# A graph layer whose row gathers are put into groups of four, each group landed before the next is issued

## The chip, the cores and the metric
One core of a Trainium2 chip runs the kernel. The metric is the device time of one launch in microseconds (us); lower is better. TensorE, VectorE (DVE), ScalarE (ACT), GpSimd (POOL) and SyncE (SP) run beside each other and meet at semaphores; SP and POOL start transfers on the core's 16 DMA engines.

## The reference
One layer of a graph network on 12,500 nodes with 128 features and 200,000 edges, sorted by destination:

```python
h = jnp.maximum(_layernorm(x, axis=-1), 0.0)
Qv = h @ W_Q.T ; Ku = h @ W_K.T
score = einsum('md,md->m', Qv[dst], Ku[src]) / sqrt(128) * exp(-edge_dt)
# for each destination: keep its 16 best edges, softmax over them -> alpha
msgs = h[src_s] @ W_msg.T
agg = segment_sum(alpha[:, None] * msgs, dst_s)
out = x + relu(h @ W_self.T + agg)
```
`h[src]` is a gather of 200,000 rows of 512 bytes in no order: that gather is what the change is about.

## The kernel before
The normalised rows h are first written to a table in HBM (`H_table`). Then the kernel works through B = 100 batches of NB = 125 destination nodes. The edges of a batch stand in up to T = 18 tiles of 128 edges. For each tile, one indirect DMA issued by POOL fetches 128 rows of 512 bytes (64 KB) into a row buffer `Et[b % 7]`, one row per partition (`gather`, L593, which the profile counts at L595). The first three batches gather raw rows of x and normalise them in place; all later ones gather from `H_table`. There are NE = 7 row buffers, so a batch's gathers may begin when batch b-7 has been used up (`PM.wait(eng, b - NE, "agg3")`).

**The loop of POOL (L608 to L642).** Tiles 16 and 17 come first, each in a run-time `If` on the batch's edge count; then tiles 1 to 15 in order (tile 0 is copied by ACT from the last tile of the batch before, L1068; only batch 0 gathers it). After the loop two values are loaded to work out the next batch's edge count. Tile t signals `s_gp[t % 8]`, except tiles 1, 16 and 17, which signal `s_g`. `landed(eng, b, t)` makes an engine wait until tile t of batch b is wholly in the buffer. In the kernel before POOL itself calls it only for the tile issued some seven or eight gathers earlier (AHEAD = 8, L624 to L629). At tile 5 it also waits for every `s_g` gather so far (L631) and then releases `s_er`, for which DVE waits before it reads a batch.

**Who reads the rows.** DVE multiplies the rows by the queries that TensorE has put into PSUM, in five pieces (`scores`, L834): tiles 0-3, 4-7, 8-11, 12-13 and 14-17; each first waits until its tiles have landed. It then reduces (L839), splits and spreads the scores (L846 to L863), picks the best 16 of the batch before (`choose`, L873 to L904), weighs them (L908 to L917), and builds the node masks of batch b+2 (L807). ACT scales the masks (L1085) and TensorE sums the weighted rows (`aggregate`, L1212). 

**The queue of SP (L557 to L566).** For each batch it issues, in order: three small loads of edge data (`meta`, L498), a block of h (L510), `spread` (L505: 576 KB of edge destinations, the same 4.5 KB on each of 128 partitions), a block of x (L515) and the store of a finished batch (L519). `spread` is issued when DVE has made the masks of the batch before it.

Of the kernel before, what the change touches and what calls it, by code (L numbers as in the profile page):

```python
# [26 lines left out]
def gnn_kernel(nc, x, src, dst, ew, w_self, w_msg, w_q, w_k, out):  # L27
# [23 lines left out]
    SURE = 16  # L51
# [15 lines left out]
    with ctx:  # L67
# [202 lines left out]
        def landed(eng, b, t):  # L270
            if b >= 0:
                k = t % AHEAD
                eng.wait_ge(s_gp[k], 16 * ((1 if k < 2 else 2) * b + t // AHEAD + (0 if k == 1 else 1)))
# [302 lines left out]
        @block.gpsimd  # L576
        def _(eng):
            small = dict(allow_small_or_imprecise_dtypes=True)
            IO.mark(eng.iota(iota[:, :], pattern=[[1, 128]], base=0, channel_multiplier=0, **small), "iota")
            IO.mark(eng.iota(pidx[:, :], pattern=[[0, 1]], base=0, channel_multiplier=1, **small), "pidx")  # L580
            IO.mark(eng.iota(boff[:, :], pattern=[[NB, B]], base=0, channel_multiplier=0, **small), "boff")
            IO.mark(eng.iota(boffp[:, :], pattern=[[NB, B]], base=0, channel_multiplier=1, **small), "boffp")
            IO.mark(eng.iota(thr[:, :], pattern=[[0, 1]], base=0, channel_multiplier=NB, **small), "thr")
            IO.mark(eng.iota(eid, pattern=[[1, RUN]], base=0, channel_multiplier=RUN, **small), "eid")
            IO.mark(eng.iota(cmask[:, :], pattern=[[-1, NR]], base=0, channel_multiplier=1, **small), "cmask")
            IO.mark(eng.iota(pad[:, :], pattern=[[0, CAP]], base=0, channel_multiplier=-1, **small), "pad")
            IO.mark(eng.iota(pad16[:, :], pattern=[[0, CAP]], base=-1, channel_multiplier=0, **small), "pad16")
            VS.wait(eng, "wini")
            eng.indirect_dma_start(out=wrun, out_offset=None, in_=dst2,
                                   in_offset=bass.IndirectOffsetOnAxis(ap=wini[:, 0:1], axis=0)).then_inc(s_run, 16)  # L590
            VS.wait(eng, "zero")

            def gather(b, t, signal):  # L593
                q = b % NE
                return eng.indirect_dma_start(  # L595
                    out=Et[q][:, t * 128:(t + 1) * 128], out_offset=None, in_=x if b < RAW else H,
                    in_offset=bass.IndirectOffsetOnAxis(ap=idx[b % NI][:, t:t + 1], axis=0)).then_inc(signal, 16)

            total = eng.alloc_register("total")
            eng.reg_mov(total, 0)  # L600

            def edges_of(b):
                r0 = eng.value_load(alrow[0:1, b:b + 1], min_val=0, max_val=M)
                r1 = eng.value_load(alrow[0:1, b + 1:b + 2], min_val=0, max_val=M)
                return eng.snap(r1 - r0, min_val=0, max_val=M)

            n = None
            for b in range(B):  # L608
                VA.wait(eng, b, "idx")
                PM.wait(eng, b - NE, "agg3")  # L610
                if b == 2:
                    AS.wait(eng, "zero1")
                if b == RAW:
                    eng.wait_ge(s_ht, 16 * nht)
                    AS.wait(eng, "zero2")
                AC.wait(eng, b - NE, "cp")
                if b > 0:
                    for t in range(SURE, T):
                        with eng.If(n > (t - 1) * 128):
                            gather(b, t, s_g)  # L620
                            eng.reg_add(total, total, 16)
                eng.reg_add(total, total, 16)
                for t in range(1 if b else 0, SURE):
                    if t in (AHEAD, AHEAD + 1) and b > 0:  # L624
                        landed(eng, b - 1, t)
                    elif t >= AHEAD and t != AHEAD + 1:
                        landed(eng, b, t - AHEAD)
                    elif t < AHEAD and t != 1:
                        landed(eng, b - 1, t + AHEAD)  # L629
                    if t == 5 and b > 0:  # L630
                        eng.wait_ge(s_g, total)  # L631
                        eng.sem_inc(s_er, 1 if b > 1 else 2)
                    gather(b, t, s_g if t == 1 else s_gp[t % AHEAD])
                if b == 0:
                    VS.wait(eng, "cp")
                    n = edges_of(0)
                    for t in range(SURE, T):
                        with eng.If(n > (t - 1) * 128):
                            gather(b, t, s_g)
                            eng.reg_add(total, total, 16)  # L640
                if b + 1 < B:
                    n = edges_of(b + 1)  # L642
            walk, general = relay(eng, "Pool")
            walk(FLAGS)
            general()
# [663 lines left out]
```

## Time and profile before

| | us |
|---|---|
| median of 3 runs | 2059.93 (2058.58 to 2061.06) |
| the profiled execution | 2056.62 |
| its span, first to last instruction | 2054.8 |
| POOL busy | 1492.1 |
| DVE busy | 1478.5 |
| TensorE busy (matmul) | 1400.2 |
| ACT busy | 1048.6 |

The profile comes from one execution. A busy time counts only the time inside instructions of an engine; what lies between two of them stands apart, as idle time with the event that ended it ("issue" where the profile shows no event). In rows of the timeline the columns are start, duration, engine, line, operation, output and input, count, and in brackets the idle time before it.

### The profile page before, as it was taken

The numbers are of one execution on the slowest core, as the hardware profiler recorded it, in microseconds if no ns is written. First come the engines' busy times: TensorE is split into PE (matmuls) and PEld (weight loads), VectorE is DVE, ScalarE is ACT, GpSimd is POOL, SyncE is SP. The second block draws the span as 40 slices with busy tenths as digits, with TensorE's granted clock in tenths as the row PEclk, the third lists the DMA queues.
The fourth block names the chain that finished last, engine by engine and source line by source line (L and its number), as shares of the span: only waits on it lengthen the run. The fifth ranks groups of instructions, "written<-read, shape, count | busy, mean of one in ns | idle before, by whom it ended". The sixth has DMA issues, their size and how long they took to land. (4 is left out here: it accounts for less than half of the span.)

```text
span 2054.8 us, 46867 instructions
## 1 busy us (share of the span) xinstructions
PE 1400.2 (68%) x15213; PEld 1299.1 (63%) x15214; DVE 1478.5 (72%) x4992; ACT 1048.6 (51%) x3259; POOL 1492.1 (73%) x1579
## 2 busy tenths in 40 slices
PE   0048888877767767767677767777776777767765
PEld 0037778767667656666667666666665666656654
DVE  5558888877777776767777767777676676776764
ACT  2656656654545545545455454554554545545543
POOL 5467777777777777777777777777777777777771
PEclk9977888898888998988888797888889878888987
DMA  7643333333333333333333333333333333333320
GB/s 222 214 128 98 103 101 103 103 99 101 90 97 101 91 95 100 88 98 100 86 101 89 97 102 86 102 90 97 100 90 97 91 96 100 94 92 101 99 59 22
DMA packets 115830, 206.56 MB, mean 101 GB/s; under 512 B 31660, under 2 KB 75090, under 8 KB 114044
## 3 DMA queue, kind: packets, MB, share of 16 engines
q0 software_dynamic: 50192, 103.42, 19.2%
q1 hardware_dynamic: 64763, 97.27, 14.7%
q8 instruction: 121, 1.98, 0.4%
q10 hardware_dynamic: 626, 2.84, 0.4%
q14 instruction: 128, 1.05, 0.2%
HBM read 186.96 MB, written 16.44 MB: 99 GB/s over the span
## 5 line engine op out<-in xcount | busy, mean ns | idle before, releaser
L595 POOL DMA_INDIRECT X<-H_table,idx x660 | 626.3, 949 | 216.7 <-issue 212.7
L1085 ACT ACTIVATE X<-OT,w 128x125 f32<-128x125 bf16 x1792 | 530.0, 386 | 41.0 <-DVE w L917 41.0
L595 POOL DMA_INDIRECT E<-H_table,idx x437 | 414.4, 948 | 134.7 <-issue 133.5
L1058 ACT ACTIVATE OT<-pT 128x512 bf16<-128x512 f32 (+1 forms) x500 | 274.4, 549 | 433.1 <-PE pT L1187 417.3
L595 POOL DMA_INDIRECT Z<-H_table,idx x420 | 398.2, 948 | 128.5 <-issue 127.5
L1187 PE MATMUL pT<-identb,O 125*128 125x128 bf16 x1800 | 205.2, 238 | 264.1 <-DVE X L834 227.6
L1187 PEld LDWEIGHTS pT<-identb,O 125*128 125x128 bf16 x1800 | 132.4, 106 | 310.9 <-issue 244.4
L1176 PE MATMUL pG<-G,O 125*128 125x128 bf16 x3600 | 299.8, 243 | 0.0
L839 DVE TENSOR_REDUCE s<-X 128x8 f32<-128x1024 f32 x200 | 268.6, 1343 | 0.0
L1176 PEld LDWEIGHTS pG<-G,O 125*128 125x128 bf16 x3600 | 261.5, 111 | 0.1
L1219 PE MATMUL pS<-Dm,OT 128*128 128x145 bf16 x1800 | 213.2, 303 | 1.4 <-DVE Dm L863 1.4
L1219 PEld LDWEIGHTS pS<-Dm,OT 128*128 128x128 bf16 x1800 | 194.9, 137 | 1.4 <-DVE Dm L863 1.4
L1212 PE MATMUL pU<-X 128*128 128x125 f32 x1512 | 191.9, 285 | 5.3 <-ACT X L1085 5.2
L1212 PEld LDWEIGHTS pU<-X 128*128 128x128 f32 x1512 | 183.0, 200 | 10.5 <-issue 6.7
L1200 PE MATMUL pAW<-V,O 125*128 125x9 bf16 x1800 | 60.8, 168 | 138.7 <-DVE V L904 138.7
L1176 PE MATMUL pS<-G,O 125*128 125x128 bf16 x600 | 71.5, 279 | 116.7 <-DVE Dm L863 116.7
L1200 PEld LDWEIGHTS pAW<-V,O 125*128 125x128 bf16 x1800 | 51.8, 96 | 155.9 <-DVE V L904 155.9
L1212 PE MATMUL pU<-X,E 128*128 128x125 f32 x1080 | 137.5, 288 | 3.7 <-ACT X L1085 2.3
L1212 PEld LDWEIGHTS pU<-X,E 128*128 128x128 f32 x1080 | 132.1, 202 | 6.3 <-issue 3.4
L1176 PEld LDWEIGHTS pS<-G,O 125*128 125x128 bf16 x600 | 48.1, 123 | 134.2 <-DVE Dm L863 134.2
L1212 PE MATMUL pU<-X,Z 128*128 128x125 f32 x1008 | 125.9, 284 | 2.0 <-ACT X L1085 2.0
L1212 PEld LDWEIGHTS pU<-X,Z 128*128 128x128 f32 x1008 | 120.9, 199 | 4.1 <-issue 2.6
(195 smaller groups left out, 2386.6 us busy)
## 6 DMA issues: line engine op xcount, KB each, us to landing
rawi<-D_table SPq DMA_DIRECT2D x50, 576.0 KB
ewt<-D_table SPq DMA_DIRECT2D x50, 576.0 KB
X<-H_table,idx POOLq DMA_INDIRECT x660
E<-H_table,idx POOLq DMA_INDIRECT x437
Z<-H_table,idx POOLq DMA_INDIRECT x420
hb<-H_table SPq DMA_DIRECT2D x100, 62.5 KB
xb<-in_x SPq DMA_DIRECT2D x100, 62.5 KB
out<-ob SPq DMA_DIRECT2D x100, 62.5 KB
```

What stands on the lines that cost most here:

```text
L595: return eng.indirect_dma_start(out=Et[q][:, t * 128:(t + 1) * 128], out_offset=None, in_=x if b < RAW else H, in_offset=bass.IndirectOffs ...
L839: yield VM.mark(eng.tensor_reduce(s[:, t:t + n], junk[:, t * 128:(t + n) * 128].rearrange("p (t d) -> p t d", d=128), AX.X, ALU.add), b, f ...
L1058: AT.mark(eng.activation(OT[b % 3][:, q0[g]:q0[g] + GQ[g], :].rearrange("p t n -> p (t n)"), pT[:, 0:GQ[g] * 128], ACT.Copy), b, f"T{g}")
L1085: last = eng.activation(weighted(c)[:, t * 128:t * 128 + NB], OT[c % 3][:, t, 0:NB], ACT.Copy, scale=w[:, t:t + 1])
L1176: last = eng.matmul(gx(g)[:, k * 128:(k + 1) * 128], lhsT=O[b % 3][0:NB, t * 128:(t + 1) * 128], rhs=G3[b % 2][0:NB, i, :], start=(i == 0) ...
L1187: last = eng.matmul(pT[:, k * 128:(k + 1) * 128], lhsT=O[b % 3][0:NB, t * 128:(t + 1) * 128], rhs=identb[0:NB, :], start=True, stop=True)
L1200: last = eng.matmul(pW[:, t, :, :].rearrange("p i v -> p (i v)"), lhsT=O[b % 3][0:NB, t * 128:(t + 1) * 128], rhs=V3[0:NB, :, :].rearrange ...
L1212: last = eng.matmul(pU[:, 0:NB], lhsT=Et[d % NE][:, t * 128:(t + 1) * 128], rhs=weighted(d)[:, t * 128:t * 128 + NB], start=(t == 0), stop ...
L1219: last = eng.matmul(pS[:, 0:3 * SLOT + 1], lhsT=OT[b % 3][:, t, :], rhs=Dm[:, t, 0:3 * SLOT + 1], start=(t == 0), stop=(t == T - 1))
```

## The change
POOL waits in four more places of each batch. Before tiles 5, 9 and 13 it waits until the up to four tiles before (2 to 4, 5 to 8, 9 to 12) have landed, and at the head of a batch until tiles 13, 14 and 15 of the batch before have landed. The gathers, their order, their buffers and their semaphores stay as they are. Nothing else in the kernel differs.

```diff
@@ -607,6 +607,8 @@
             n = None
             for b in range(B):
                 VA.wait(eng, b, "idx")
+                for k in range(13, SURE):
+                    landed(eng, b - 1, k)
                 PM.wait(eng, b - NE, "agg3")
                 if b == 2:
                     AS.wait(eng, "zero1")
@@ -627,6 +629,9 @@
                         landed(eng, b, t - AHEAD)
                     elif t < AHEAD and t != 1:
                         landed(eng, b - 1, t + AHEAD)
+                    if t in (5, 9, 13):
+                        for k in range(max(2, t - 4), t):
+                            landed(eng, b, k)
                     if t == 5 and b > 0:
                         eng.wait_ge(s_g, total)
                         eng.sem_inc(s_er, 1 if b > 1 else 2)
```

## Rows read from the trace of the kernel before

**Rows 1.** The page's busy times: us, share of the span, instructions.
```profile
PE 1400.2 (68%) x15213; PEld 1299.1 (63%) x15214; DVE 1478.5 (72%) x4992; ACT 1048.6 (51%) x3259; POOL 1492.1 (73%) x1579
```

**Rows 2.** Groups of instructions, POOL: count, busy, mean ns, idle before by releaser.
```profile
L595 POOL DMA_INDIRECT X<-H_table,idx x660 | 626.3, 949 | 216.7 <-issue 212.7 <-DMA X<-H_table,idx 3.7 <-PE pU L1212 0.3
L595 POOL DMA_INDIRECT E<-H_table,idx x437 | 414.4, 948 | 134.7 <-issue 133.5 <-DMA Z<-H_table,idx 0.9 <-PE pU L1212 0.3
L595 POOL DMA_INDIRECT Z<-H_table,idx x420 | 398.2, 948 | 128.5 <-issue 127.5 <-DMA Z<-H_table,idx 0.6 <-DMA X<-H_table,idx 0.3
```

**Rows 3.** Timeline of POOL: tiles 13 and 15, and the next batch's first gather.
```profile
1011.85 0.95 POOL L595 DMA_INDIRECT Z<-H_table,idx  x1 [0.30 <-issue]
...
1014.34 0.94 POOL L595 DMA_INDIRECT Z<-H_table,idx  x1 [0.30 <-issue]
1015.59 0.94 POOL L595 DMA_INDIRECT E<-H_table,idx  x1 [0.30 <-issue]
```

**Rows 4.** Timeline, batch 99: gathers of tiles 13 and 15, DVE's starts behind them.
```profile
2010.64 0.94 POOL L595 DMA_INDIRECT E<-H_table,idx  x1 [0.30 <-issue]
...
2013.14 0.94 POOL L595 DMA_INDIRECT E<-H_table,idx  x1 [0.30 <-issue]
2013.27 0.42 DVE L834 TENSOR_TENSOR X<-E,pS 128x256 f32<-128x256 f32 x1 [1.63 <-DMA E<-H_table,idx]
...
2016.53 0.69 DVE L834 TENSOR_TENSOR X<-E,pT 128x512 f32<-128x512 f32 x1 [2.76 <-issue]
```

**Rows 5.** Timeline of POOL: tiles 1 and 5 of batch 1, first gather of batch 3.
```profile
40.89 0.94 POOL L595 DMA_INDIRECT E<-in_x,idx  x1 [2.41 <-DVE D L735]
...
50.31 0.94 POOL L595 DMA_INDIRECT E<-in_x,idx  x1 [4.74 <-issue]
...
110.01 0.94 POOL L595 DMA_INDIRECT X<-H_table,idx  x1 [14.67 <-issue]
```

**Rows 6.** Timeline of POOL: tile 1 and a late tile 5.
```profile
955.70 0.94 POOL L595 DMA_INDIRECT X<-H_table,idx  x1 [0.30 <-issue]
...
961.73 0.94 POOL L595 DMA_INDIRECT X<-H_table,idx  x1 [1.35 <-issue]
```

**Rows 7.** Timeline of DVE: the pieces that wait for tiles 13 and 15.
```profile
1014.43 0.42 DVE L834 TENSOR_TENSOR X<-Z,pS 128x256 f32<-128x256 f32 x1 [0.97 <-DMA Z<-H_table,idx]
...
1018.55 0.69 DVE L834 TENSOR_TENSOR X<-Z,pT 128x512 f32<-128x512 f32 x1 [3.55 <-issue]
```

**Rows 8.** Timeline: the first of 46 waits for tile 13 and for tile 15.
```profile
442.51 0.95 POOL L595 DMA_INDIRECT X<-H_table,idx  x1 [0.31 <-issue]
...
445.01 0.94 POOL L595 DMA_INDIRECT X<-H_table,idx  x1 [0.30 <-issue]
...
445.59 0.42 DVE L834 TENSOR_TENSOR X<-X,pS 128x256 f32<-128x256 f32 x1 [1.12 <-DMA X<-H_table,idx]
...
449.61 0.69 DVE L834 TENSOR_TENSOR X<-X,pT 128x512 f32<-128x512 f32 x1 [3.44 <-issue]
```

**Rows 9.** Timeline: POOL behind DVE, twice, and the clearing by ACT.
```profile
16.05 0.14 DVE L683 CAST wini<-win 128x1 int32<-128x1 f32 x1
...
16.48 1.09 POOL L589 DMA_INDIRECT wrun<-in_dst,wini  x1 [9.06 <-DVE wini L683]
...
74.61 0.18 DVE L733 CAST idx<-pAW 128x18 int32<-128x18 f32 x1 [14.24 <-PE pAW L1160]
...
75.66 0.94 POOL L595 DMA_INDIRECT Z<-in_x,idx  x1 [11.92 <-DVE dec L734]
...
107.70 1.02 ACT L1005 ACTIVATE X<-zc 128x256 f32<-128x256 f32 x3 [5.73 <-DMA H_table<-X]
```

**Rows 10.** Timeline of SP: the 576 KB transfer of the batch of rows 3.
```profile
1014.51 0.36 SPq L505 DMA_DIRECT2D ewt<-D_table  x1
```

**Rows 11.** Stretches of half a microsecond: their length, TensorE's granted clock, DMA share, GB/s.
```profile
1016.50:1017.00 0.50, 1.00 1.04 396
...
2015.00:2015.50 0.50, 1.00 0.11 25
2015.50:2016.00 0.50, 1.00 0.00 0
```

## The prediction
> **What bounds the kernel now.** Busy time alone doesn't tell: POOL has 73%, DVE 72%, TensorE 68% [rows 1]. I went on to the groups of POOL. From 110 us on it issues 660 + 437 + 420 = 1517 gathers, of 0.95 us each, and nearly all the idle time before them (0.31 us each) is "issue": no event ended it [rows 2]. The timeline shows the same thing step by step: gathers start 1.25 us apart, from one batch into the next without a seam [rows 3]. First to last gather is 2013.14 - 110.01 = 1903 us [rows 4, 5], and 1516 steps of 1.255 us fill exactly that. So POOL's issue rate sets 1903 of 2055 us; only four steps in that stretch are longer than 1.5 us, by 2.5 us together (one of them in [rows 6]). What stands around it is a head of 110 us and a tail of 42 us. The other engines follow: DVE takes up a piece of the scores as soon as its tiles have landed [rows 7]. Whatever makes POOL wait between two gathers is therefore paid in full, once for each wait.
>
> **What the change adds.** No instruction with a busy time of its own; three waits inside a batch and one between batches. Each sits on the bounding engine, with all later gathers queued behind it, and DVE, ACT and TensorE wait for those. Waits that are already met are free: the kernel before has several ahead of each gather and still keeps 0.30 us. The new ones are not met, for they ask for the gather issued last.
>
> *The wait itself.* The step after a group is the time L from the start of its last gather until it is seen to have landed, plus POOL's restart, in place of 1.25 us. L is read where DVE stood idle for a tile. Tile 13: started 1011.85, DVE 1014.43, so 2.58 us [rows 3, 7]; 442.51 to 445.59 is 3.08 [rows 8]; 2010.64 to 2013.27 is 2.63 [rows 4]. Over the 46 batches in which tile 13 can be told by its buffer and DVE was idle before it, [rows 8] the first and [rows 4] the last, L runs from 2.55 to 4.63 with a median of 2.80. I take 2.80 for a gather that meets no large transfer.
>
> *The restart.* DVE ended L683 at 16.19 and POOL, which waited for it, started at 16.48: 0.29 us [rows 9]. DVE's own restart, some 0.02 us, is in L already, so 0.27. A wait within a batch costs 2.80 + 0.27 - 1.25 = 1.82 us, and three of them 5.5 us.
>
> *The wait between batches.* Behind it stand the two run-time branches for tiles 16 and 17, which now lie under the running gather. The nearest row is batch 2, whose indices were ready at 74.79 and whose first gather started at 75.66: 0.87 us [rows 9]. Batch 3 waited for a clearing by ACT that ended at 108.72 [rows 9] and began at 110.01 [rows 5], 1.29. I take 1.1 between them: 2.80 + 1.08 - 1.25 = 2.6 us.
>
> *The collision.* Once in a batch SP issues the 576 KB of `spread`; here at 1014.51, and some 2 us later the DMA engines are full, at 396 GB/s [rows 10, 11]. Tile 15, issued at 1014.34, was seen only at 1018.55: 4.21 us [rows 3, 7]; 445.01 to 449.61 is 4.60 [rows 8]. Of 46 such waits the median is 3.96. At worst a gather just behind it took until 961.73 - 0.29 = 961.44, or 5.7 us after 955.70 [rows 6]. `spread` hangs on DVE's masks, which will keep their place behind the last scores, so about one of the four waits will meet it: + 3.96 - 2.80 = 1.2 us.
>
> *Sum of a batch:* 5.5 + 2.6 + 1.2 = 9.3 us on 19.6. For 97 batches (3 to 99) that is 902 us. The bounds: L = 2.55 throughout, restarts of 0.27 and 0.85, and a collision that always falls between waits give 3 x 1.57 + 2.15 = 6.9, or 666 us; L = 3.39 throughout (the tail, below) and a collision worth 5.7 - 3.39 give 3 x 2.41 + 3.4 + 2.3 = 12.9, or 1255 us.
>
> *The head.* Batches 0 to 2 gather while the rows are loaded, and landing is slow there: tile 5 of batch 1, which waits for tile 1, started 9.4 us after it [rows 5]. Eleven waits are added. The loads thin out towards 110 us, so I take some 6 us, between this and the 2.8 of later. With 6 us each, batch 0 gets 3 x 5 us, batch 1 starts near 60 instead of 41 and ends near 92 instead of 63; the 11.9 us that batch 2 waited for its indices [rows 9] and 14.7 before batch 3 [rows 5] then swallow most, and batch 3 starts near 126 instead of 110. With 3 us each those two pauses swallow everything. So 0 to 35 us; I take 16.
>
> *The tail.* Its last gathers are counted; what follows is the same work, priced at nothing. Buffers: seven are there, gathers come later, so waits on batch b-7 stay met. DVE, 72% busy, gets a period of 28.9 us for some 14.8 us of work (1478.5 over 100 batches). If TensorE's granted clock changes with its longer pauses, that too lies beside POOL, and would have to cost 9 us a batch to show.
>
> Total: 2056.6 (the profiled execution) + 902 + 16 = **2975 us**, 45% more. The profiled execution lies 3.3 us under the median of 2059.9, which is small beside the rest. A measurement of this kernel can tell some 0.2%, 4 us.
>
> **A rule against the change.** The rows say that a landing takes 2.6 us or more from a start and lies wholly under the two gathers that follow. The Trainium skill (DMA: Bandwidth & Descriptors, Rules for kernel authors) asks for just that: issue early and wait on the semaphore late; the change does the reverse. The same page (Anatomy of one DMA) puts a transfer from POOL's queue at about 2.0 us plus bytes / 436e9: 2.15 us for 64 KB, an estimate, against 2.55 at least here. By it a wait inside a batch would cost 1.2 us, not 1.8, and the whole would end near 2720.
>
> **Rivals.**
> 1. *A group's last gather is seen sooner than DVE's starts tell.* In the tail the bytes of the gather of 2013.14 have moved by 2015.5, thinly at the end [rows 11], so I put it at 2.1 us after its start. If the semaphore stood then, the waits cost 3 x 1.12 + 1.9 + 1.2 = 6.5 us, and the time is 2057 + 630 + 16 = 2703. Against it: none of the 92 waits of DVE is under 2.5. 11%.
> 2. *A gather with none behind it is seen later.* Every last one of a group would be of that kind, and the trace has one: 2013.14, seen at 2016.53, 3.39 us with no `spread` in the way [rows 4], while its bytes had moved at least 1.0 us before [rows 11]. Then 3 x 2.41 + 3.2 + 1.2 = 11.7 us, 1135 in all: 3208. One row is thin, and 3.39 lies inside the spread of the others. 20%.
> 3. *Not slower.* The wait is met by the time that POOL could issue again. That needs L under 1.25 - 0.27 = 0.98 us, hardly more than the instruction itself; below it the four waits cost nothing and the time is 2057 us, and if an emptier ring also shortened the 0.30 us between gathers, as much as 0.3 x 1517 = 455 us less. But after the pause of 14.7 us, with nothing in flight, the steps are 1.25 us again. 1%.
> 4. *The waits don't bind*, because the counts asked for are reached by other gathers. Each semaphore is counted per tile and batch, so this needs an error in my reading: 2057 us. 1%.
>
> **How the numbers follow.** 67% for the sum, with its own range of 2800 to 3150 (7.5 to 11 us a batch). The range of 2740 to 3220 leaves out most of rival 1, half of rival 2, and rivals 3 and 4, together under 25%, and takes in the rest. Slower 98%; faster and the same 1% each.
>
> **What would show it.** POOL's steps would be 1.25 us within a group and near 3.1 behind tiles 4, 8 and 12, 3.9 behind 15; its idle time before gathers would grow from 480 to about 1380 us at the same busy time and the same 1517 gathers. Rival 1 has the plain step near 2.4, rival 2 near 3.7. One wait in four should be longer, the one that falls behind L505. The last gather should start near 2930. It is wrong if POOL's gathers change their 0.94 us, or if the steps come out and the period of a batch doesn't.

## The result, and the profile after

The changed kernel takes 3009.68 us (median of 8 runs, 3002.97 to 3016.05) against 2060.40 before: a ratio of 1.461, 95% interval 1.459 to 1.462. The forecast was 2975 us. The profiled execution has a span of 3006.4 us.

The page of after: busy times of all engines, then the chain of work that ended last, by engine.

```profile
PE 1482.7 (49%) x15213; PEld 1364.0 (45%) x15214; DVE 1498.1 (50%) x4992; ACT 1050.3 (35%) x3259; POOL 1490.9 (50%) x1579
...
DMA 36%; POOL 31%; issue 25%; DVE 4%; POOLq 2%; ACT 1%; PE 1%; SPq 0%; ACTq 0%; DVEq 0%
```

Every engine has the instructions of before [rows 1], and busy times within 6% of it; the added 950 us are idle time on all of them. The chain now goes through landings: DMA stands in it with 36%. The groups of POOL, with the columns of [rows 2]:

```profile
L595 POOL DMA_INDIRECT X<-H_table,idx x660 | 625.0, 947 | 618.5 <-DMA X<-H_table,idx 326.4 <-issue 183.8 <-DVE dec L739 108.3
L595 POOL DMA_INDIRECT E<-H_table,idx x437 | 414.3, 948 | 398.3 <-DMA E<-H_table,idx 206.0 <-issue 120.3 <-DVE dec L739 72.0
L595 POOL DMA_INDIRECT Z<-H_table,idx x420 | 398.4, 949 | 388.6 <-DMA Z<-H_table,idx 206.9 <-issue 107.6 <-DVE dec L739 69.8
```

The same 1517 gathers at the same 0.95 us, and 1405 us of idle time in front of them where there were 480. What the view puts down to L739 is the wait at the head of a batch: the landing of tiles 13 to 15 ended it, and the profile names an instruction of DVE that ended near it (L738 and L739 write the indices and decays of a batch five ahead, so POOL does not wait for them here). One batch in the timeline of POOL, tiles 4, 5, 8, 9, 12 and 13 of it, then its tile 15 and the next batch's first gather:

```profile
1041.92 0.94 POOL L595 DMA_INDIRECT Z<-H_table,idx  x1 [0.30 <-issue]
1045.34 0.94 POOL L595 DMA_INDIRECT Z<-H_table,idx  x1 [2.48 <-DMA Z<-H_table,idx]
...
1049.22 0.95 POOL L595 DMA_INDIRECT Z<-H_table,idx  x1 [0.30 <-issue]
1052.75 0.94 POOL L595 DMA_INDIRECT Z<-H_table,idx  x1 [2.58 <-DMA Z<-H_table,idx]
...
1056.49 0.94 POOL L595 DMA_INDIRECT Z<-H_table,idx  x1 [0.30 <-issue]
1059.82 0.94 POOL L595 DMA_INDIRECT Z<-H_table,idx  x1 [2.39 <-DMA Z<-H_table,idx]
...
1062.32 0.94 POOL L595 DMA_INDIRECT Z<-H_table,idx  x1 [0.30 <-issue]
1066.13 0.94 POOL L595 DMA_INDIRECT E<-H_table,idx  x1 [2.86 <-DVE dec L739]
```

Within a group the step is 1.25 us, as in [rows 3]; behind tiles 4, 8 and 12 it is 3.42, 3.53 and 3.33, and at the head of the next batch 3.81. The chain of waits takes such a step apart (start, duration, what):

```profile
1041.92 2.45 DMA Z<-H_table,idx
1044.37 0.02 issue
1044.39 0.02 POOLq L273
1044.41 0.04 issue
1044.45 0.04 POOLq L636
1044.50 0.04 issue
1044.54 0.04 POOLq L637
1044.58 0.76 issue
1045.34 0.94 POOL Z L595
...
1056.49 2.54 DMA Z<-H_table,idx
1059.04 0.02 issue
1059.06 0.04 POOLq L273
1059.10 0.72 issue
1059.82 0.94 POOL Z L595
```

These two landings, counted from the gather's start, take 2.45 and 2.54 us (that of tile 8, left out here, 2.74). Then POOL's sequencer passes the wait (L273), at tile 5 also the wait for the `s_g` gathers and the release for DVE (L636, L637), and needs a further 0.72 to 0.76 us until the next gather starts. From the landing to that start it is 0.97 and 0.78 us: this is called the restart below. Over all 97 batches from the fourth on, the timeline and the chain give:

| step behind | landing, median / mean | restart, median | step, median / mean | step as forecast |
|---|---|---|---|---|
| tile 4 | 2.51 / 2.62 | 0.97 | 3.49 / 3.65 | 3.07 |
| tile 8 | 2.75 / 2.99 | 0.79 | 3.53 / 3.78 | 3.07 |
| tile 12 | 2.52 / 2.55 | 0.79 | 3.31 / 3.44 | 3.07 |
| tile 15 | 2.58 / 2.61 (DVE's starts) | 1.08 (difference) | 3.66 / 3.78 | 3.88 |

The four means less 4 x 1.25 are 9.65 us a batch, 936 us in 97. The first gather of batch 3 starts at 127.6 us instead of 110.0, the last one at 2966.8, and the tail is 39.6 us: 936 + 17.6 - 2.1 gives the 951.6 by which the span grew.

### The profile page after: what moved, and what is told of

Same layout as the page of the kernel before. It is cut to its first block, busy times and chain, and to the rows that moved or that the text cites. A ratio compares the mean times of both kernels' runs of the same rounds, so it can differ in the third digit from the quotient of the medians.

```text
span 3006.4 us, 47663 instructions
## 1 busy us (share of the span) xinstructions
PE 1482.7 (49%) x15213; PEld 1364.0 (45%) x15214; DVE 1498.1 (50%) x4992; ACT 1050.3 (35%) x3259; POOL 1490.9 (50%) x1579
## 4 chain that ended last, share of the span: by engine, by line
DMA 36%; POOL 31%; issue 25%; DVE 4%; POOLq 2%; ACT 1%; PE 1%; SPq 0%; ACTq 0%; DVEq 0%
DMA X<-H_table,idx 15%; POOL X L595 13%; DMA E<-H_table,idx 10%; DMA Z<-H_table,idx 10%; POOL E L595 9%; POOL Z L595 9%; DVE X L839 2%; POOLq L603 1%; ACT X L1005 1%; DVE pen L881 0%; PE pU L1217 0%; DMA X<-in_x 0%; POOLq L273 0%; DMA MR<-META_table 0%; DVE dec L739 0%
## 5 line engine op out<-in xcount | busy, mean ns | idle before, releaser
L1192 PE MATMUL pT<-identb,O 125*128 125x128 bf16 x1800 | 233.0, 263 | 1148.0 <-DVE X L839 1136.5
L1192 PEld LDWEIGHTS pT<-identb,O 125*128 125x128 bf16 x1800 | 153.6, 118 | 1196.3 <-issue 1156.2
L1181 PE MATMUL pG<-G,O 125*128 125x128 bf16 x3600 | 373.1, 278 | 0.0
L1181 PEld LDWEIGHTS pG<-G,O 125*128 125x128 bf16 x3600 | 332.9, 131 | 0.1
L839 DVE TENSOR_TENSOR X<-X,pG 128x512 f32<-128x512 f32 x126 | 85.7, 684 | 340.1 <-DMA X<-H_table,idx 340.1
L1224 PE MATMUL pS<-Dm,OT 128*128 128x145 bf16 x1800 | 177.6, 269 | 1.4 <-DVE Dm L868 1.4
L839 DVE TENSOR_TENSOR X<-E,pG 128x512 f32<-128x512 f32 x90 | 61.2, 684 | 233.2 <-DMA E<-H_table,idx 233.0
L839 DVE TENSOR_TENSOR X<-Z,pG 128x512 f32<-128x512 f32 x84 | 57.3, 684 | 223.9 <-DMA Z<-H_table,idx 223.9
L1224 PEld LDWEIGHTS pS<-Dm,OT 128*128 128x128 bf16 x1800 | 160.8, 119 | 1.4 <-DVE Dm L868 1.4
L1217 PEld LDWEIGHTS pU<-X,Z 128*128 128x128 f32 x1008 | 123.0, 200 | 12.4 <-issue 7.8
L1181 PE MATMUL pS<-G,O 125*128 125x128 bf16 x600 | 62.2, 253 | 117.5 <-DVE Dm L868 117.5
```

The source lines that it names most:

```text
L839: yield VM.mark(eng.tensor_tensor(junk[:, c0:c0 + n], Et[b % NE][:, c0:c0 + n], gx(g)[:, 0:n], ALU.mult), b, f"s{g}")
L1181: last = eng.matmul(gx(g)[:, k * 128:(k + 1) * 128], lhsT=O[b % 3][0:NB, t * 128:(t + 1) * 128], rhs=G3[b % 2][0:NB, i, :], start=(i == 0) ...
L1192: last = eng.matmul(pT[:, k * 128:(k + 1) * 128], lhsT=O[b % 3][0:NB, t * 128:(t + 1) * 128], rhs=identb[0:NB, :], start=True, stop=True)
L1217: last = eng.matmul(pU[:, 0:NB], lhsT=Et[d % NE][:, t * 128:(t + 1) * 128], rhs=weighted(d)[:, t * 128:t * 128 + NB], start=(t == 0), stop ...
L1224: last = eng.matmul(pS[:, 0:3 * SLOT + 1], lhsT=OT[b % 3][:, t, :], rhs=Dm[:, t, 0:3 * SLOT + 1], start=(t == 0), stop=(t == T - 1))
```

## The experiments

Each edit is against the changed kernel (called "after"), where nothing else is said. Times of before that stand beside them are from the same chip; where no range is given, the time is that of one run. The time of after, 3009.7 us, is the one that stands beside 2060.4 for before. Beside the experiments before took 2054.9 to 2061.3 us, so a difference of 6 us to after can be the chip's.

**Two gathers left in flight.** The four places keep a wait, but for an older gather.

```diff
-                for k in range(13, SURE):
+                for k in range(13, SURE - 2):
-                        for k in range(max(2, t - 4), t):
+                        for k in range(max(2, t - 4), t - 2):
```

> The same four places of a batch have a wait, but each leaves the two gathers issued last in flight (it asks for the tile three back, and for tile 13 at the head). The trace of after has a landing at 2.45 to 2.54 us from the start of a gather. Theory A (the cost is the landing of the newest gather, which nothing covers): the tile three back has then landed 0.05 us after the newest gather began, so POOL's steps stay at 1.25 us and the time is that of before, 2060 us, within 15 us for the waits that meet the 576 KB transfer of SP. Rival B (the added waits cost by their number: 9.65 us a batch for 14 of them is 0.69 us each): this kernel keeps 6 of the 14, so some 4.1 us a batch and 2460 us.

Measured: 2161.1 us (2155.4 to 2175.8) against 2054.9, ratio 1.053, interval 1.048 to 1.058. So the count of waits is not what costs: 0.1 of the price is left, and rival B's 2460 us is far off. But it is not nothing either, as theory A had it. The steps behind tiles 4, 8, 12 and 15 have means of 1.47, 1.30, 1.51 and 1.81 us, 1.09 us a batch, 106 us in all. The timeline of POOL at a head of a batch, the chain of waits there, and SP:

```profile
1680.79 0.94 POOL L595 DMA_INDIRECT E<-H_table,idx  x1 [0.30 <-DMA E<-H_table,idx]
1682.92 0.94 POOL L595 DMA_INDIRECT Z<-H_table,idx  x1 [1.20 <-DVE idx L738]
```
```profile
1678.29 3.44 DMA E<-H_table,idx
1681.73 0.36 issue
```
```profile
1679.11 0.36 SPq L505 DMA_DIRECT2D ewt<-D_table  x1
```

The wait asks for tile 13, which started at 1678.29 and took 3.44 us to land; SP issued its 576 KB 0.8 us behind it. From the landing at 1681.73 to the gather at 1682.92 are 1.19 us of restart, and the step is 2.13 us. The expectation had left the restart out: a gather three back has 3 x 1.25 = 3.75 us for its landing and POOL's restart together. A usual landing of 2.5 us leaves 1.25, enough for a restart of 0.79 or 0.97 in a batch, and next to nothing over for the 1.1 and more of a head. So the head grew most (54 of its 96 steps are over 1.4 us) and tile 8 least. It is not the restart alone: tile 12, with the restart of tile 8, grew more. In this kernel SP issues the 576 KB behind tiles 11 to 16 in 89 of 100 cases, beside the gathers that the head's wait asks for. What share of the 106 us that transfer has was not tried.

**One gather left in flight** (`SURE - 1` and `t - 1` in the same two lines).

> The same with one gather left in flight. Theory A: the tile asked for lands 2.5 - 1.25 = 1.25 us after the newest gather began, so the landing alone would cost nothing more; what stands bare is POOL's restart, 0.72 to 0.78 us within a batch and 1.1 at the head: steps of 2.0 and 2.35 us, 3 x 0.75 + 1.1 = 3.4 us a batch and with one collision of about 1 us 4.4, so 2390 to 2490 us. If the restart were the 0.27 us of the prediction: 3 x 0.27 + 1.1 + 1 = 2.9 us, 2340 us. Rival B: 10 of the 14 waits, 6.9 us a batch, 2730 us.

Measured: 2514.1 us, somewhat above theory A's 2390 to 2490 and far from rival B's 2730. The median steps are 2.13, 2.05, 2.37 and 2.40. The plain ones, 2.05 to 2.13, are the 1.25 that a landing still needs plus 0.8 of restart: a first sign that 0.27 was too little. The mean behind tile 12 is 2.78: SP issues its 576 KB behind tiles 11 and 12 in 74 of 100 cases here, so this wait meets it more often than the others.

**One single wait per group.**

```diff
+                    early = {4: (4, 5), 8: (8, 9), 12: (12, 13), 5: (), 9: (), 13: ()}.get(t, (t,))
+                    for u in early:
...
                     if t in (5, 9, 13):
-                        for k in range(max(2, t - 4), t):
-                            landed(eng, b, k)
-                    if t == 5 and b > 0:
+                        landed(eng, b, t - 1)
+                    if t == 6 and b > 0:
                         eng.wait_ge(s_g, total)
```

> Groups as in after, but tiles 5, 9 and 13 have one single wait, for the newest gather, and what else stood before them (the wait on the gather eight before, the wait for the s_g gathers and the release of s_er) moves one gather earlier or later, where it is met. Theory A1 (POOL restarts late because a wait with several semaphores stands as an instruction of its own, and the gather is made ready only behind it: 0.72 to 0.78 us, against 0.29 for the first indirect transfer, which has one wait): the step after tiles 4, 8 and 12 falls by 0.45 us from 3.49, 3.53 and 3.31 (medians), 1.35 us a batch, so 3010 - 130 = 2880 us. Rival A2 (the 0.7 us follow any landing that POOL waits for): steps as in after, but for 0.15 us at tile 5, 2995 us. Rival B (by the number of waits): 10 of 14 fall away in the batch, 3010 - 97 x 6.9 = 2340 us.

Measured: 2824.4 us (2821.7 to 2827.6), ratio 1.374, interval 1.371 to 1.377; that is 769 us over its before instead of 949, 180 us less. POOL's timeline shows tile 4 and the next group, and the chain, behind tile 8 of another batch, landing and restart by themselves:

```profile
1067.00 0.94 POOL L595 DMA_INDIRECT Z<-H_table,idx  x1 [0.30 <-issue]
1069.75 0.94 POOL L595 DMA_INDIRECT Z<-H_table,idx  x1 [1.80 <-DMA Z<-H_table,idx]
```
```profile
2195.58 2.75 DMA E<-H_table,idx
2198.33 0.26 issue
2198.59 0.94 POOL E L595
```

The median steps behind tiles 4, 8 and 12 are 2.77, 3.20 and 2.78 us, 0.72, 0.33 and 0.53 less. A1 stands, and with more than it asked for but at tile 8: against the usual landing of 2.5 us POOL restarts in 0.27 us when the gather has one wait, and in 0.79 (0.97 at tile 5) when it has five. The chain agrees in the one place that it shows: 0.26 us, and no instruction of the sequencer in between. Less 0.27, the landing of tile 8 is 2.93 us here instead of 2.75; why was not asked. Rival B falls again. The run does not show what the sequencer does in the half microsecond.

**The small transfer instead of 576 KB.**

```diff
-                eng.dma_start(dB[q][:, :], D16[0:1, bass.ds(r, CAP)].to_broadcast([128, CAP])).then_inc(s_db[q], 16)
+                w = CAP if b < 5 else 128
+                eng.dma_start(dB[q][:, 0:w], D16[0:1, bass.ds(r, w)].to_broadcast([128, w])).then_inc(s_db[q], 16)
```

> After, with the transfer of 576 KB cut to its first 128 columns (32 KB) from batch 5 on: the node masks of the rest are then stale, so that part of the scores and sums is left out of the result. Theory A with the collision as the prediction priced it (1.2 us a batch): the means of the four long steps come down to their medians or a little under, 3.4, 3.35, 3.3 and 3.6 us instead of 3.65, 3.78, 3.44 and 3.78; 1.0 us a batch, 3010 - 95 = 2915 us. If the transfer is not what stretches the landings: 3010 us, with the long steps as spread as before.

Measured: 2997.5 us, 12 less than after, and 5 of them are there in before too (2054.9 for 2060.4). The four steps have means of 3.64, 3.73, 3.41 and 3.76, 0.1 us a batch less in all: next to unchanged. The 576 KB that I priced at 1.2 us a batch cost 0.1 in this kernel. The next run asks whether they ever stretched a landing.

**The same edit in the kernel before.**

> The kernel before, with the 576 KB transfer cut to its first 128 columns from batch 5 on: the node masks of the rest are stale, so that part of the scores and sums is left out of the result. In the trace of before, DVE saw tile 15 at a median of 3.7 us after its start (79 waits) and tile 13 at 2.78. Theory F (the 576 KB transfer stretches the landings around tile 15): tile 15 comes down to 2.6 to 2.8 us. Rival G (it is the small loads and stores of SP that stand beside it, or DVE's own order): it stays near 3.7. The time is that of before by both, 2060 us within 5, since POOL's rate sets it.

Measured: 2052.7 us against 2056.5, and the wait for tile 15, from the gather's start to DVE's, came down from a median of 3.70 to 2.70 us (82 waits). In the timelines of POOL and DVE, with [rows 3, 7] for comparison:

```profile
1012.12 0.94 POOL L596 DMA_INDIRECT Z<-H_table,idx  x1 [0.30 <-issue]
```
```profile
1014.72 0.69 DVE L835 TENSOR_TENSOR X<-Z,pT 128x512 f32<-128x512 f32 x1 [1.83 <-issue]
```

So theory F holds for the kernel before: the transfer does stretch a landing it runs into. (Tile 13 stays where it was, 2.83 us in the median for 2.78.) In after it runs into few that POOL waits for. Timeline of SP in after, and of POOL around it:

```profile
1020.77 0.36 SPq L505 DMA_DIRECT2D rawi<-D_table  x1
```
```profile
1019.74 0.94 POOL L595 DMA_INDIRECT X<-H_table,idx  x1 [0.30 <-issue]
1023.51 0.94 POOL L595 DMA_INDIRECT X<-H_table,idx  x1 [2.82 <-DMA X<-H_table,idx]
```

SP issues it between the start of tile 8 and that of tile 9 in 60 of its 100 issues, and in 29 more just behind tile 9; in the case shown the DMA engines are fullest (424 GB/s) between 1022.5 and 1023.0, some 2 us later, when tile 8 has mostly landed (its median is 2.75 us) and the newest gather of the next group is not yet out. In before, 67 of the 100 fell behind tiles 13, 14 or 15.

**Small blocks too.** The small transfer, and from batch 5 on blocks of h, x and output of 16 rows instead of 125 (`m = NB if b < 5 else 16` in the three transfers).

> After, with the 576 KB transfer cut as in the run with the small one, and from batch 5 on the block of h, the block of x and the store cut from 125 rows to 16: most of the output and of the queries is left out. In the trace of after the landing of tile 8 has a median of 2.75 and a mean of 2.99 us, those of tiles 4 and 12 2.51 and 2.52; tile 8 is the one beside which SP issues these blocks. If they stretch it: its landing falls to 2.5 and the step behind it from 3.78 (3.73 with the small transfer alone) to 3.3 in the mean, 0.45 us a batch, and 2997 - 44 = 2955 us. If not: 2997 us, and what is left are the three loads of edge data or something that is not SP's.

Measured: 2978.8 us. The landing of tile 8 went from a median of 2.75 (mean 2.99) to 2.56 (2.76), the mean step behind it from 3.73 to 3.55: 0.18 us a batch, and the time fell by 19 us. So the small blocks account for about half of what tile 8's landing has over the others'; the rest (three loads of edge data are left beside it) stays open.

**Only the wait at the head of a batch.**

```diff
-                    if t in (5, 9, 13):
-                        for k in range(max(2, t - 4), t):
-                            landed(eng, b, k)
```

> Of the four waits of a batch only the one at its head, for tiles 13 to 15. Theory A (each unmet wait is paid once and by itself): the step after tile 15 is 3.78 us in the mean as in after, 2.53 more than 1.25, so 97 x 2.5 = 245 us: 2305 us. Rival E (the waits are only so dear in fours, because POOL runs behind and SP's 576 KB moves into them): a single one would meet it seldom or always, 2.4 or 3.7 us, 2290 or 2420 us. Rival B (by number of waits): 3 of 14, 2.1 us a batch, 2260 us.

Measured: 2299.6 us against 2061.3. The mean step behind tile 15 is 3.84 (after: 3.78). Theory A gave 2305; rival B's 2260 and rival E's "always" (2420) fall, its "seldom" (2290) is too near to be told apart.

**Only the wait before tile 9.**

```diff
-                for k in range(13, SURE):
-                    landed(eng, b - 1, k)
-                    if t in (5, 9, 13):
+                    if t == 9:
```

> Of the four waits of a batch only the one before tile 9, for tiles 5 to 8. Theory A: the step after tile 8 is 3.3 us where it meets nothing and up to 3.8 in the mean, 2.1 to 2.5 us a batch, 2265 to 2305 us. Rival B: 4 of 14 waits, 2.8 us a batch, 2330 us.

Measured: 2269.5 us, within theory A's range and not rival B's 2330; the mean step behind tile 8 is 3.45. Head and tile 9 cost 238 and 208 us, 2.5 and 2.1 us a batch. Each wait costs alone what it costs beside the others (2.53 and 2.53 us in after), within 0.4 us. The three waits on tiles 13 to 15 at the head cost more than the four before tile 9, which is against rival B once more.

**A wait behind nearly every gather.**

```diff
-                for k in range(13, SURE):
-                    landed(eng, b - 1, k)
+                landed(eng, b - 1, 15)
-                    if t in (5, 9, 13):
-                        for k in range(max(2, t - 4), t):
-                            landed(eng, b, k)
+                    if t > 2:
+                        landed(eng, b, t - 1)
```

> Each gather of tiles 3 to 15, and the first of a batch, waits until the one before has landed: 14 unmet waits a batch instead of 4. Theory A, with the restart of 0.78 us: 13 x (2.55 + 0.78 - 1.25) + 2.4 + 1 = 30.4 us a batch, and some 60 us in the head, 5070 us. With the restart of 0.3 us, should the wait for the newest gather be carried by the gather itself: 13 x 1.6 + 2.4 + 1 = 24.2 us, 4470 us. Rival C (a gather alone in the queue lands sooner than one with others ahead of it, so that the price of a wait falls when there are more): steps well under 2.8 us, below 4400 us.

Measured: 5105.8 us, 36 above theory A's sum with the late restart. POOL's timeline is a row of single steps:

```profile
2011.67 0.94 POOL L595 DMA_INDIRECT X<-H_table,idx  x1 [0.30 <-issue]
2014.91 0.94 POOL L595 DMA_INDIRECT X<-H_table,idx  x1 [2.30 <-DMA X<-H_table,idx]
```

The median steps within the batch lie between 3.26 and 3.35 us but behind tiles 5 and 6 (3.49 and 3.88). Rival C falls: a gather alone in flight lands no sooner, 3.27 - 0.78 = 2.49 us. And two waits before a gather already give the late restart: the chain, which shows ten such steps at the end, has 0.75 to 0.77 us. Behind tiles 5 and 6 stand SP's 576 KB (in 90 of 100 cases) and its small loads. The means there are 3.82 and 3.97 us, where the plain steps have 3.3: with every landing waited for, SP's transfers do cost some 1.2 us a batch.

**The head's wait behind its branches.** The kernel with single waits, with this besides:

```diff
-                for k in range(13, SURE):
-                    landed(eng, b - 1, k)
...
+                    if t == 1:
+                        landed(eng, b - 1, 15)
```

> The kernel with one single wait per group, whose wait at the head of a batch is now also a single one and stands behind the run-time branches, right before tile 1 (tiles 16 and 17, where there are any, go out before it, and their group is 13 to 17). If the 3.66 us behind tile 15 are 2.5 us of landing and 1.1 us of branches and register work behind the wait: the step before tile 1 becomes 2.5 + 0.27 = 2.8 us, 0.9 less, so 2824 - 97 x 0.9 = 2740 us. If the head's extra does not come from what stands behind the wait: 2824 us.

Measured: 2699.1 us (2695.5 to 2701.6), ratio 1.312, interval 1.309 to 1.314; 125 us less than with the head's wait in front. Timeline of POOL, tile 15 and tile 1 of a batch without tile 16:

```profile
1013.05 0.94 POOL L595 DMA_INDIRECT E<-H_table,idx  x1 [0.30 <-issue]
1016.06 0.94 POOL L595 DMA_INDIRECT Z<-H_table,idx  x1 [2.06 <-DMA E<-H_table,idx]
```

In the 38 batches without tile 16 the median is 2.77 us. With the head's wait in front it was 3.94 in these same batches (3.66 is the median of all, 3.60 that of the batches with tile 16): 1.2 us less, where 0.9 were expected, so the head's extra does come from what stands behind the wait. In the other 58, tile 16 goes out 1.25 us after tile 15 and tile 1 another 1.51 behind it, for the wait asks for tile 15 and not for 16; that I had overlooked, and it makes these batches 2.1 us cheaper (1.25 + 1.51 for 3.60 + 1.25). Part comes back elsewhere: the mean step behind tile 12 rose from 2.88 to 3.49 us. SP now issues its 576 KB behind tiles 9 to 12 in 88 of 100 cases, where they most likely meet this wait; that was not tried by itself.

## Why the prediction was right, and where its terms were not

**What bounds the kernel.** Right: the gathers of POOL. Every microsecond by which their four steps grew is in the span, and the other engines only wait longer.

**The wait itself, 1.82 us each.** Measured 2.40, 2.53 and 2.19 us in the mean. The mechanism held; both halves were mis-sized, in opposite directions. *The landing* was taken at 2.80 from DVE's waits in before; it is 2.51 at tiles 4 and 12 (medians). Tile 13 is seen at 2.59 in after, and in before its waits have their floor at 2.53, so the 2.80 held something of its surroundings there. It was not the 576 KB, without which it stayed at 2.83; which other traffic it was, the runs don't show. *The restart* was taken at 0.27 from a gather with a single wait [rows 9]; with five waits it is 0.79 or 0.97. The term that was wrong is "The restart": that row showed a POOL instruction behind one wait, the change puts five before it, and I took the one for the other. With one wait the 0.27 proved exact (0.26 in the chain).

**The wait between batches, 2.6 us.** Measured 2.53 in the mean. Its restart of 1.08, from a place with the same branches behind the wait, was nearly right (3.78 - 2.61 = 1.17 in the mean), and its landing of 2.80 was 0.2 too long. The run with the wait behind the branches shows that what stands behind the wait makes the extra.

**The collision, 1.2 us.** Measured 0.1. That the 576 KB stretch a landing was right (2.70 us without them, 3.70 with them). The size was read from 46 waits with a median of 3.96; over all 79 batches of before in which DVE stood idle for tile 15 it is 3.70, so 0.9 to 1.0 and not 1.2. That one of four waits would meet them was not: they keep their place behind DVE's masks, as I said, but that place is now behind tile 8, and they move in the gap. The 5.7 us that I read from the late tile 5 [rows 6] was most likely no landing either. The same place, tile 5 of batch 46, starts late in the changed kernel, by 2.5 us over the median; so do tile 5 of batch 85 and tile 13 of batches 26, 39, 65 and 91. The chain shows one of these:

```profile
821.71 2.52 DMA X<-H_table,idx
824.23 0.02 issue
824.25 0.04 POOLq L273
824.29 3.20 issue
827.50 0.94 POOL X L595
```

The landing is a usual 2.52 us; what is long is POOL's own way to the next instruction, 3.20 instead of 0.72. Tile 5 of batches 46 and 85 starts late in all twelve traces, those of before and of its small transfer too. The four places at tile 13 do so in every kernel that has a wait before tile 13 and in no other. All six lie at multiples of 6.5 batches, to the nearest whole one. That points at the instruction stream and not at a transfer; what it is was not tried.

**The sum.** 9.3 forecast, 9.65 measured. In means, the four landings and the collision were forecast at 4 x 2.80 + 1.2 = 12.4 us and took 2.62 + 2.99 + 2.55 + 2.61 = 10.8, 1.6 less; the four restarts were forecast at 3 x 0.27 + 1.08 = 1.9 and took 1.03 + 0.79 + 0.89 + 1.17 = 3.9, 2.0 more. The forecast came out within 1.2% because these errors cancelled. That is luck: the bounding engine, the four unmet waits and their form were right, the size of the parts was not.

**The head, 16 us.** 17.6. The course was the one forecast: batch 1 starts at 65.1 us ("near 60") and issues its last gather at 93.2 ("near 92"), batch 3 starts at 127.6 ("near 126"). **The tail and the cover**, priced at nothing: the tail is 2 us shorter. TensorE's granted clock fell from 0.858 to 0.762 in the mean, and nothing of the span is left for it to account for.

**The rivals.** Rival 1 (landing seen at 2.1 us): no, the chain's shortest is 2.40. Rival 2 (later with none behind it, 3.39 us): no, DVE saw tile 15, the last of its group, at a median of 2.58 us in 95 batches; the one row of the tail was a late one. Its plain step of 3.7 was nearer to the measured 3.49 and 3.53 behind tiles 4 and 8 than my 3.07, by the wrong mechanism; behind tile 12 (3.31) mine was nearer. Rivals 3 and 4: no.

**The rule on waiting late**, and its figure. The Trainium skill (DMA: Bandwidth & Descriptors, Anatomy of one DMA) gives about 2.0 us plus bytes over bandwidth, an estimate of 2.15 for 64 KB; the chain has 2.40 at least and 2.51 as a median, with 0.94 us of issuing inside. The measurement decides: the figure is low by 0.36 us for this gather. The Trainium skill's rule itself (the same page, Rules for kernel authors: issue early, wait late) is what the runs bear out, with the size of "late": 106 us are left of 949 when two gathers stay in flight.

## What to carry to other kernels

On the engine that bounds, a wait for its own newest transfer costs its landing plus the restart, less the step that it would have taken; here 2.51 + 0.79 - 1.25. The older the transfer waited for, the less, by 1.25 us for each gather in between, until landing and restart together fit into the time that POOL takes to issue those in between. Price landing and restart apart, each from a row of the same form: as many waits before the instruction, and the same branches behind them. And ask where the other queues' transfers will stand under the new period before adding a collision for them.

## What the runs showed that I had not expected

- POOL restarts in 0.27 us when the gather has a single wait, in 0.76 when it has two and in 0.79 to 0.97 when it has five; single waits alone gave back 180 us of 949.
- A landing is no shorter when the gather is alone in flight: 2.49 us, against 2.51 with the two before it still on their way. More than two or three are never in flight here, for a landing of 2.5 us is only two steps of 1.25.
- Waits for an older gather are free only if its landing and POOL's restart both fit: for the gather three back they have 3.75 us, a usual landing and the restart of a head take nearly all of it, and these waits cost 106 us.
- At fixed places of POOL's instruction stream a step takes up to 2.5 us more, for a reason that the runs don't show. In before 1.0 us of it shows at two of these places and nothing at the others; behind an unmet wait of several semaphores 2.4 to 2.5 us do, behind a single one mostly 1.4 to 1.6.
